# The last eight tiles of a transformer layer: roots in two batches, and half of the tiles summed through TensorE and ScalarE

**Profile.** The page is one execution under the profiler, slowest core; times in us unless marked ns, Lnnn a source line. Parts: engine busy times, 40 slices in busy tenths (PEclk is TensorE's granted clock), DMA queues, the critical chain, the costliest instruction groups (busy, mean ns, idle before and its releaser), DMA issues.

```text
span 3339.4 us, 68738 instructions; the slowest of 8 cores (3299.7 to 3339.4 us)
## 1 busy us (share of the span) xinstructions
PE 3058.7 (92%) x25136; PEld 2291.6 (69%) x25264; DVE 2210.3 (66%) x4893; ACT 1075.7 (32%) x1758; POOL 131.9 (4%) x254
## 2 busy tenths in 40 slices
PE   2999999999999999969999988998799998999990
PEld 1655555555555555548888877887788887888880
DVE  5845666666666666666455676776667765777775
ACT  2535666666666666530000012222112220000004
POOL 1000000000000000000000000000000000001100
PEclk8999999999999999988899999999899999999995
DMA  9908667667666766862333656778656769466677
GB/s 167 153 12 113 92 97 109 96 96 109 94 97 90 104 91 91 110 179 81 95 107 102 184 169 166 211 207 204 167 161 199 205 191 210 135 197 211 208 250 292
DMA packets 197320, 488.32 MB, mean 146 GB/s; under 512 B 79936, under 2 KB 148544, under 8 KB 162112
## 3 DMA queue, kind: packets, MB, share of 16 engines
q0 software_dynamic: 29664, 228.75, 39.3%
q1 hardware_dynamic: 167328, 255.16, 24.9%
HBM read 495.54 MB, written 185.60 MB: 204 GB/s over the span
## 4 chain that ended last, share of the span: by engine, by line
PE 73%; DVE 10%; DMA 8%; DVEq 3%; issue 3%; ACT 2%; SPq 0%; ACTq 0%; POOLq 0%
PE pb L672 34%; PE pb L526 27%; PE pb L614 5%; DVE stx L884 3%; PE pb L598 2%; DMA s_yn<-XREG 2%; DMA XREG<-xin 2%; DVE BIG L1065 1%; PE pb L692 1%; DMA BIG<-s_yn 1%; DMA XREG<-ss_in 1%; ACT XREG L865 1%; PE pb L592 1%; PE pb L624 1%; PE pb L594 1%
## 5 line engine op out<-in xcount | busy, mean ns | idle before, releaser
L672 PE MATMUL pb<-WREG,BIG 128*128 128x256 bf16 x9152 | 1059.2, 278 | 46.4 <-DVE WREG L1024 29.7
L526 PE MATMUL pb<-BIG,WREG 128*128 128x512 bf16 x4256 | 1089.0, 381 | 9.3 <-DMA WREG<-wq 4.3
L672 PEld LDWEIGHTS pb<-WREG,BIG 128*128 128x128 bf16 x9152 | 910.9, 100 | 170.3 <-issue 49.4
L526 PEld LDWEIGHTS pb<-BIG,WREG 128*128 128x128 bf16 x4256 | 397.2, 98 | 342.7 <-issue 11.0
L672 PE MATMUL pb<-BIG 128*128 128x256 bf16 x5120 | 586.4, 275 | 0.0
L672 PEld LDWEIGHTS pb<-BIG 128*128 128x128 bf16 x5120 | 505.6, 99 | 63.0 <-issue 0.3
L788 ACT ACTIVATE WREG<-pb 128x512 bf16<-128x512 f32 x704 | 415.3, 599 | 294.6 <-PE pb L598 186.5
L811 ACT COPY XREG<-pb 128x512 f32<-128x512 f32 x128 | 73.7, 584 | 958.1 <-PE pb L672 531.7
L614 PEld LDWEIGHTS pb<-XREG,WREG 128*128 128x128 bf16 x3072 | 220.3, 98 | 114.8 <-issue 4.6
L798 ACT COPY XREG<-pb 128x387 f32<-128x387 f32 x512 | 246.6, 482 | 152.0 <-PE pb L614 147.4
L614 PE MATMUL pb<-XREG,WREG 128*128 128x129 bf16 x3072 | 263.5, 221 | 4.1 <-ACT WREG L788 1.2
(11 more groups left out here) (141 smaller groups left out, 2590.3 us busy)
## 6 DMA issues: line engine op xcount, KB each, us to landing
WREG<-s_w SPq DMA_DIRECT2D x88, 1024.0 KB, 7.2
BIG<-s_w SPq DMA_DIRECT2D x40, 1024.0 KB, 6.6
WREG<-wq POOLq DMA_DIRECT2D x32, 1024.0 KB, 11.1
s_w<-wo POOLq DMA_DIRECT2D x32, 1024.0 KB, 26.8
s_w<-wb POOLq DMA_DIRECT2D x32, 1024.0 KB, 26.7
BIG<-xin POOLq DMA_DIRECT2D x20, 1024.0 KB, 61.1
s_at<-WREG SPq DMA_DIRECT2D x128, 128.0 KB, 10.5
s_a<-XREG SPq DMA_DIRECT2D x128, 128.0 KB, 6.6
```

Source lines behind the costliest of these rows:

```text
L526: mm = pe.matmul(bank[:], lhs[:, kt * 128:kt * 128 + 128], BT[:, x0:x0 + 4, kt * 128:kt * 128 + 128], start=(kt == 0), stop=(kt == KT - 1))
L672: mm = pe.matmul(out, a[:, k, 128 * tt:128 * tt + 128], b[:, 256 * k:256 * k + 256], start=(k == 0), stop=(k == 15 and not moe))
```

**Old kernel.**

| what | value |
|---|---|
| time before, median of 3 | 3332.34 us (3330.79 to 3335.61) |
| the profiled execution | 3340.95 us, span of its slowest core 3339.4 us |
| spans of the eight cores in it | 3299.7 to 3339.4 us |
| busy share PE, DVE, ACT, POOL | 92%, 66%, 32%, 4% |
| read and written over the span | 204 GB/s |
| granted clock, last of 40 slices | 5 tenths of full speed |

**Computes.**

```python
def _layernorm(x, axis=-1, eps=1e-5):
    m = jnp.mean(x, axis=axis, keepdims=True)
    v = jnp.var(x, axis=axis, keepdims=True)
    return (x - m) / jnp.sqrt(v + eps)
...
def _L0_attn_ref(x, Wq, Wk, Wv, Wo):          # x (2, 8192, 4096)
    Q = (x @ Wq.T).reshape(B, S, H, DH).transpose(0, 2, 1, 3)
    K = x @ Wk.T
    V = x @ Wv.T
    ...
    out = _sliding_window_attn(Qr, Kr, V, SCALE, WINDOW)
    out = out.transpose(0, 2, 1, 3).reshape(B, S, HD)
    return out @ Wo.T

def _L0_ffn_ref(x, W_base, b_base, W_gate, W_thr, b_thr, A_w, B_w):
    base = jnp.einsum('bsd,od->bso', x, W_base) + b_base
    ...
    moe = jnp.einsum('ner,ne,eor->no', h, w, B_w) * SCALING
    return base + moe.reshape(base.shape)

x = x + _layernorm(_L0_attn_ref(_layernorm(x, axis=-1), ...), axis=-1)
x = x + _layernorm(_L0_ffn_ref(_layernorm(x, axis=-1), ...), axis=-1)
return x
```

**Patch.** The variances of four tiles are aggregated and their roots, reciprocals and shifts taken in one instruction each, in two batches. Behind the first batch ScalarE normalises tiles 0 to 3 as before, and VectorE adds them, one of them before the last product's sums and three behind the second batch. For tiles 4 to 7 VectorE normalises both parts; TensorE adds the two bf16 operands by two matmuls with the identity into a bank of PSUM, 512 columns at a time, ScalarE copies the bank to a second ring of six SBUF buffers, and SyncE stores it. The stores of the two halves alternate.

```diff
--- before.py
+++ after.py
@@ -259,6 +259,10 @@
         tl_st = [sem(f"tl_st{i}") for i in range(6)]
         tl_ld = [sem(f"tl_ld{i}") for i in range(8)]
         ft_ac = sem("ft_ac")
+        fs_dv = sem("fs_dv")
+        id_pe = sem("id_pe")
+        ev_ac = sem("ev_ac")
+        pt_st = [sem(f"pt_st{i}") for i in range(6)]
 
         BT = BIG.rearrange("p (t c) -> p t c", t=16)
         FA = [BIG[:, 8192 * u:8192 * u + 8192].rearrange("p (k q) -> p k q", k=16) for u in range(7)]
@@ -307,6 +311,9 @@
         mv = mv8.rearrange("p (t k) -> p t k", t=8)
         L = BR[NCP - 1]
         OS6 = [h.bitcast(F32) for n in ("n1", "n2", "s22") for h in
+               (BS[L[n]][:, 0:2048], BS[L[n]][:, 2048:4096])]
+
+        OP6 = [h.bitcast(F32) for n in ("s21", "s12", "s11") for h in
                (BS[L[n]][:, 0:2048], BS[L[n]][:, 2048:4096])]
 
         def tail_f(k):
@@ -429,12 +436,29 @@
                     if p == 6 and 14 <= C < NCP - 2:
                         ring_load(C - 14)
             tail_load(7)
-            for o in range(32):
+
+            def added_store(k, q):
+                o = 4 * k + q
                 sp.wait_ge(out_dv, 32 + o + 1)
-                sp.dma_start(out=y2.ap()[8 + o // 4, :, 1024 * (o % 4):1024 * (o % 4) + 1024],
+                sp.dma_start(out=y2.ap()[8 + k, :, 1024 * q:1024 * q + 1024],
                              in_=OS6[o % 6]).then_inc(tl_st[o % 6], 16)
+
+            def summed_store(k, q):
+                o = 4 * (k - 4) + q
+                sp.wait_ge(ev_ac, 2 * o + 2)
+                sp.dma_start(out=y2.ap()[8 + k, :, 1024 * q:1024 * q + 1024],
+                             in_=OP6[o % 6]).then_inc(pt_st[o % 6], 16)
+
+            for q in range(4):
+                added_store(0, q)
+            for k in range(4, 8):
+                for q in range(4):
+                    summed_store(k, q)
+                    if k < 7:
+                        added_store(k - 3, q)
             for b in range(6):
-                sp.wait_ge(tl_st[b], 16 * len(range(b, 32, 6)))
+                sp.wait_ge(tl_st[b], 16 * len(range(b, 16, 6)))
+                sp.wait_ge(pt_st[b], 16 * len(range(b, 16, 6)))
             for b in range(2):
                 sp.wait_ge(out_st[b], 16 * 16)
 
@@ -727,6 +751,18 @@
                     if c == 0 and hs >= 2 and p == 2:
                         turn_hw(2 * hs - 2)
 
+            pe.wait_ge(e_dv, e_cnt(NCP - 1, 2, 1))
+            for o in range(32):
+                k, q = 4 + o // 8, o % 8
+                if q == 0:
+                    pe.wait_ge(fs_dv, k - 3)
+                if o >= 8:
+                    pe.wait_ge(ev_ac, o - 7)
+                ft = tail_f(k)[:, 512 * q:512 * q + 512] if q < 7 else AST[k]
+                pe.matmul(pb[o % 8][:], ident[:], ft, start=True, stop=False)
+                pe.matmul(pb[o % 8][:], ident[:], tail_y(k)[:, 512 * q:512 * q + 512],
+                          start=False, stop=True).then_inc(id_pe, 1)
+
         def scalar_program(ac):
             ac.wait_ge(s_const, 16 * 6)
             ac.wait_ge(s_ones, 1)
@@ -864,16 +900,26 @@
                                 ac.wait_ge(y_st, 16 * (vt + 1))
                                 ac.activation(NX2, NX2, AF.Identity, scale=rnx[:, 0:1],
                                               bias=rnx[:, 1:2]).then_inc(yn_ac, 1)
-            for tt in range(8):
-                ac.wait_ge(mv_dv, 4 + tt)
-                ac.activation(sd8[:, tt:tt + 1], mv8[:, 2 * tt + 1:2 * tt + 2], AF.Sqrt,
+
+            def tail_sqrt(b):
+                ac.wait_ge(mv_dv, 4 + b)
+                ac.activation(sd8[:, 4 * b:4 * b + 4], mv[:, 4 * b:4 * b + 4, 1:2].squeeze(2), AF.Sqrt,
                               bias=eps_sb[:]).then_inc(sd_ac, 1)
-                ac.wait_ge(rs_dv, tt + 1)
+
+            tail_sqrt(0)
+            ac.wait_ge(rs_dv, 1)
+            for tt in range(4):
                 ac.wait_ge(tl_ld[tt], 32)
                 ac.activation(tail_f(tt), tail_f(tt), AF.Identity, scale=rs8[:, tt:tt + 1],
                               bias=nm8[:, tt:tt + 1])
                 ac.activation(AST[tt], AST[tt], AF.Identity, scale=rs8[:, tt:tt + 1],
                               bias=nm8[:, tt:tt + 1]).then_inc(ft_ac, 1)
+            tail_sqrt(1)
+            for o in range(32):
+                ac.wait_ge(id_pe, o + 1)
+                if o >= 12 and o % 2 == 0:
+                    ac.wait_ge(pt_st[(o // 2) % 6], 16 * (o // 12))
+                ac.copy(OP6[(o // 2) % 6][:, 512 * (o % 2):512 * (o % 2) + 512], pb[o % 8][:]).then_inc(ev_ac, 1)
 
         def vector_program(v):
             v.memset(eps_sb[:], EPS)
@@ -1188,15 +1234,26 @@
                     v.tensor_tensor(OS[q], FT[:, 1024 * q:1024 * q + 1024], YB[:, 1024 * q:1024 * q + 1024],
                                     op=OP.add).then_inc(out_dv, 1)
 
-            def tile_mean(tt):
-                v.bn_aggr(mv8[:, 2 * tt:2 * tt + 2], ST8[:, tt, :]).then_inc(mv_dv, 1)
-
-            def tile_scale(tt):
-                v.wait_ge(sd_ac, 4 + tt)
-                v.reciprocal(rs8[:, tt:tt + 1], sd8[:, tt:tt + 1])
-                v.drain()
-                v.tensor_scalar(nm8[:, tt:tt + 1], mv8[:, 2 * tt:2 * tt + 1], rs8[:, tt:tt + 1], -1.0,
-                                op0=OP.mult, op1=OP.mult).then_inc(rs_dv, 1)
+            def tail_means(b):
+                v.drain()
+                for tt in range(4 * b, 4 * b + 4):
+                    last = v.bn_aggr(mv8[:, 2 * tt:2 * tt + 2], ST8[:, tt, :])
+                last.then_inc(mv_dv, 1)
+
+            def tail_coef(b):
+                v.wait_ge(sd_ac, 4 + b)
+                v.reciprocal(rs8[:, 4 * b:4 * b + 4], sd8[:, 4 * b:4 * b + 4])
+                v.drain()
+                v.scalar_tensor_tensor(nm8[:, 4 * b:4 * b + 4], mv[:, 4 * b:4 * b + 4, 0:1].squeeze(2), -1.0,
+                                       rs8[:, 4 * b:4 * b + 4], op0=OP.mult, op1=OP.mult).then_inc(rs_dv, 1)
+                v.drain()
+
+            def tail_scale(k):
+                v.wait_ge(tl_ld[k], 32)
+                v.tensor_scalar(AST[k], AST[k], rs8[:, k:k + 1], nm8[:, k:k + 1],
+                                op0=OP.mult, op1=OP.add)
+                v.tensor_scalar(tail_f(k), tail_f(k), rs8[:, k:k + 1], nm8[:, k:k + 1],
+                                op0=OP.mult, op1=OP.add).then_inc(fs_dv, 1)
 
             def tail_tile(k):
                 v.wait_ge(ft_ac, k + 1)
@@ -1266,21 +1323,19 @@
                                 norm_part(8 * (hs - 1) + r, slot - n0)
                     if hs == 3 and slot in FIN_AT:
                         finish(FIN_AT.index(slot))
-                    if C == NCP - 1 and p in (4, 6):
-                        v.drain()
-                        t0 = 0 if p == 4 else 4
-                        for tt in range(t0, t0 + 4):
-                            tile_mean(tt)
+                    if C == NCP - 1 and p == 4:
+                        tail_means(0)
+                        tail_coef(0)
                     if C == NCP - 1 and p == 5:
-                        for tt in range(4):
-                            tile_scale(tt)
                         tail_tile(0)
-                        tail_tile(1)
-            tail_tile(2)
-            for tt in range(4, 8):
-                tile_scale(tt)
-            for k in range(3, 8):
+            tail_means(1)
+            tail_coef(1)
+            for k in (1, 2):
+                tail_scale(3 + k)
                 tail_tile(k)
+            tail_scale(6)
+            tail_scale(7)
+            tail_tile(3)
 
         with nc.Block() as block:
             @block.sync
```

**Forecast.** Transfers bound the tail: from 3265 us, 10 us for 3.3 MB, 44 us for 17.7 MB and 1 us for landing give 3320 against 3339.4 us; 19 us less, 16 after contention. Predicted 3316 us, between 3308 and 3323 us.

**Effect.** The edit saved 0.5% of the run time.

| what | before | after |
|---|---|---|
| median of 20 runs each | 3340.24 us (3325.99 to 3860.46) | 3324.07 us (3313.58 to 3834.43) |
| ratio of the comparison, 95% interval | | 0.995 (0.9934 to 0.9967), that is 11 to 22 us less |
| profiled execution, slowest core | 3339.4 us | 3323.2 us |
| tail, mean of the eight cores of it | 79.2 us | 65.5 us |

The account below looks back on a forecast made before the run.

Parts of the forecast that it names:

- The roots wait for ScalarE, and four at once remove that: Tail: VectorE's reciprocals wait 4.5 us each for ScalarE; with batched roots first sums start about 3260 us, not 3272.3 us.
- The transfers then bound the end: Tail: sums, scaling and copies can be done before 3305 us; moving 21.0 MB from 3265 us ends at 3320 us.
- 17.7 MB at 399 GB/s, and 2 to 3 us for contention: Tail transfers after the first 3.3 MB: 44 us at the store-dominated rate; 2 to 3 us off the gain for cores storing together.
- 19 us off this core's tail: Profiled core's end: 3320 us against 3339.4 us before, 19 us less, before anything is taken off for contention.
- The forecast of 16 us less: Whole kernel: the 19 us gain less 2 to 3 us for contention, as all cores store without a pause and in step.

**Why the gain came near the forecast, and the time missed.**

**The main cause, measured.** The tail of the kernel before lost time because the DMA engines had no finished sums to store. VectorE stood in reciprocals whose roots ScalarE took only after normalising a whole tile in between: six waits of 4.5 us on the slowest core, three in each half of the tiles. The second three (the second stop), with the last product's sums ahead of them, left 27 us at 126 GB/s and a DMA share of 0.32. The tail, from the start of a core's last product matmul to its end, is 79.2 us before and 65.5 us after as the mean of the eight cores. It moves nearly the same bytes, 21.9 and 22.1 MB, at a mean of 277 GB/s and a DMA share of 0.76 before, and at 338 GB/s and 0.97 after. The kernel takes 0.995 of the time (0.9934 to 0.9967). With only the roots of tiles 4 to 7 taken at once, ahead of the sums of tile 2, the tail was 67.5 us, 11.7 of the 13.7 us.

**"The roots wait for ScalarE, and four at once remove that": right.** The waits went from six of 4.5 us to one of 0.49 and one of 0.91 us. The first sum comes 1.2 us before the last product matmul of its core instead of 8.8 us after it. With the roots batched and all eight tiles summed by VectorE as before, the tail was 64.5 us and the ratio 0.9952 (0.9905 to 1.0), the same as with the whole change within the scatter.

**"The transfers then bound the end": right.** With half of the tail's stores left out, 8.4 MB, and all sums made, the tail fell by 23.5 us to 42.0 us. This is also why the sums through TensorE and ScalarE are worth nothing beside the batched roots. With them but with all roots one by one the tail was 68.6 us; alone the new way of summing gives 10.6 us, because it too takes the normalising of tiles 4 to 7 from between their roots; the two edits remove the same stop and their gains don't add up.

**"17.7 MB at 399 GB/s, and 2 to 3 us for contention": a mis-sized term.** The forecast let the last 17.7 MB of the tail go at the 399 GB/s of one stretch before, in 44 us. With both cores of a pair storing in their tails a full DMA share moves about 350 GB/s (core 0: 350, core 1: 336, core 4: 349, core 5: 352); when core 1 had ended, core 0 moved 421. At 352 GB/s the 17.7 MB take 50 us, not 44: 6 us more, not 2 to 3. The 399 GB/s came from the kernel before, from 3275 to 3285 us of core 6. It is the mean of two halves. The rows of core 6, then of its neighbour, core 7:

```profile
3275.00:3280.00 5.00, 0.00 (x0) 0.00 (x0) 4.22 (x5) 1.57 (x2) 0.00 (x0) 0.50 0.97 380
3280.00:3285.00 5.00, 0.00 (x0) 0.00 (x0) 4.03 (x6) 0.00 (x0) 0.00 (x0) 0.50 1.02 419
```

```profile
3275.00:3280.00 5.00, 0.00 (x0) 0.00 (x0) 2.88 (x6) 1.89 (x1) 0.00 (x0) 0.50 1.01 399
3280.00:3285.00 5.00, 0.00 (x0) 0.00 (x0) 0.38 (x2) 4.29 (x4) 0.00 (x0) 0.50 0.05 20
```

In the second half core 7 stood in its own second stop at 20 GB/s, and core 6 had 419 GB/s as if alone. So idle time of one core had been speeding up its neighbour, and that goes when both are busy. In the first half core 7 was storing at 399 GB/s, so the 380 GB/s of core 6 are not owed to an idle neighbour. Core 6 still had loads under way beside its stores: 108 of its 396 packets were of 8 KB or more, while core 7, with stores alone, had none of that size. Why a pair moves more then stays open. The Trainium skill, page "HBM Reference", section "Specifications (TRN2)", gives about 358 GB/s a core with both cores of a pair streaming and about 425 GB/s for one alone. In stretches of stores alone the traces agree, with 350 and 421.

**"19 us off this core's tail": off the wrong base, in the other direction.** The forecast shortened the tail of the slowest core of one execution. That tail, 76.0 us, was the shortest of the eight (76.0 to 83.5 us, mean 79.2). It was the core that ended last, and its neighbour had ended 15.5 us ahead of it. The slowest core after had 67.8 us, only 8.2 less, with a neighbour 6.2 us ahead of it. Over the eight cores the tail fell by 13.7 us. The forecast's mechanism implies a tail of 60 us (76.0 less 16), and 65.5 us were measured. The forecast of 16 us less is near the 16.2 us between the medians and inside the interval of 11 to 22 us, but the tail gives 13.7 us. The rate was put too high and the base too short, and these two partly cancel: that the gain came so near is in part luck.

**The predicted time of 3316 us, between 3308 and 3323 us: missed.** The step that failed is the level from which the gain was taken off. 16 us were taken from 3332.34 us, a median of three runs; over 20 runs the kernel before has 3340.24 us, 7.9 us higher, and the changed one 3324.07 us, 1.1 us above the range. By the medians of the executions that the ratio is made of, 3335.61 and 3319.42 us, the level was off by 3.3 us and the changed kernel would lie inside the range; the other 4.6 us come with the remaining executions. The range of plus or minus 7 us was made from doubts about the tail alone, and left out that the time of the slowest of eight cores varies by more: the three runs that the level came from lie within 5 us, and the 15 fastest of the 20 between 3325.99 and 3359.07 us. The last product's start ranged from 3219.4 to 3263.4 us between the cores of one execution before, and from 3222.0 to 3255.4 us after. The two latest cores before were those with the lowest mean granted clock, 0.958 and 0.959 against 0.966 to 0.970; what lowered it stays open.

**What to carry to other kernels.**

When the last stage is a chain of small dependent steps that feeds stores, look at the DMA share too, and not at the engines alone: here only the stretches without stores could be won, and the end was bytes over the rate of a full stretch. Take that rate from a stretch in which the neighbouring core is also busy and the mix of loads and stores is the same, since idle time that the change removes on all cores had been lending bandwidth to the neighbours. Take the level of a time from as many runs as the result will have, and give the range a term for its scatter. If two edits remove the same stop, try each alone; here batching the roots was enough, and the sums through TensorE and ScalarE could be left out.

**What the runs showed of the hardware.**

I had not expected how closely the pair sets the length of a tail. For each pair, the distance between the two cores' last product matmuls and the mean tail of the two ("batched roots alone" is the kernel with all roots four at once and all sums on VectorE):

| kernel | cores 0, 1 | cores 2, 3 | cores 4, 5 | cores 6, 7 |
|---|---|---|---|---|
| whole change, distance | 20.3 us | 13.6 us | 6.3 us | 16.1 us |
| whole change, mean tail | 64.2 us | 65.4 us | 67.9 us | 64.4 us |
| batched roots alone, distance | 16.1 us | 18.0 us | 5.6 us | 14.6 us |
| batched roots alone, mean tail | 63.8 us | 62.9 us | 66.9 us | 64.7 us |

In these two traces the order is without exception: the closer the two cores of a pair are in time, the longer their mean tail. In the four other traces the closest pair has the longest mean tail as well (kernel before: 3.5 us apart and 82.6 us; second batch of roots alone: 3.1 and 70.1; the new way of summing with roots one by one: 3.4 and 71.1; half of the stores left out: 9.3 and 43.3), but from about 15 us on the order is not kept. All pairs of a kernel run the same program. No run here changed the distance on purpose, so that the overlap is the cause rests on the rates.

In the five traces with all stores, in windows of 6 us with both cores of a pair over 22 us past their last product and both at a DMA share of 0.98 or more, the two together moved 650 to 744 GB/s, mostly near 700. A core whose neighbour had ended moved 404 to 422 GB/s. In the first 20 us after the later core's last product, when loads are still under way, a pair reached up to 818 GB/s in 6 us. The DMA share is no measure of any of this: it reads 1.03 both at 350 and at 421 GB/s.
